# Perceiver layer on one core: x fetched ahead for four tiles, weight preparation of the self-attention laid out anew

## The chip, the cores and the metric

The kernel runs on one core of one Trainium2 chip. The metric is the device time of one execution in microseconds (us). Five engines work side by side and meet only through semaphores: PE (TensorE, matmuls; PEld is its weight load), DVE (VectorE), ACT (ScalarE), POOL (GpSimd) and SP (SyncE, which here only issues DMAs). Each engine runs its own instructions in the order in which the program gives them.

## What is computed

One layer over x (32 batches of 64 tokens of width 128, that is 2048 tokens): cross-attention with a context of 1601 rows for each batch, self-attention inside each batch, and a feed-forward part with rounded weights. Normalisations stand ahead of each.

```python
x = x + xattn(layernorm(x), ctx_1024, lens, Wq, Wk, Wv, Wo, q_norm_w, k_norm_w)   # 16 heads of 64, rms-normed q and k
x = x + attn(layernorm(x), w_qkv, w_out)      # 16 heads, causal mask, batches of 64 tokens
x = x + ffn(layernorm(x), w_gate, w_up, w_down)

def lpbq_dequant(w):                          # feed-forward weights: blocks of 32 columns
    s = max(max(abs(block)) / 7, 1e-12)
    return clip(round(block / s), -8, 7) * s
```

All of it is float32. Where the kernel needs more precision than PE's fast float32 form gives, it splits an operand into a high part (a copy in the fast form) and a low part (the original minus the copy) and runs three matmuls instead of one.

## The kernel before

Three stages follow each other, each a block of its own with a barrier in between: `cross_attention`, `self_attention`, `ffn`. They share one large buffer in SBUF, `arena`, of 26 slots of 1024 columns (`HL`). During cross-attention the slots hold scores (slots 0 to 12 for even batches, 13 to 25 for odd ones); `arena_views` names what lies there afterwards.

Cross-attention goes over 32 batches of 13 chunks (`NC`) of context rows, in steps `(p, c)`. Steps with `p` of 32 and 33 are the drain: no more keys and scores, only the shift, exponent and value sums of the last two batches. In the drain SP already fetches what the next stage reads: the sums of cross-attention, which went through DRAM as `u_transposed`, come back for the first six token tiles (`load_u_early`, `U_EARLY` = 6). Each such load waits on `shifted`, the count of chunks whose scores have been read, since it overwrites scores.

Self-attention works on 16 tiles of 128 tokens (two batches each). It is a software pipeline over steps `i` from -10 to 15 (`STEPS`), in which each engine has its own function `step(i)`; the order inside it is the order of the work:

- PE: `turn_p(i)`, `sum_heads(i + 10)` (64 matmuls, L1495, the cross-attention's output of tile i + 10 into the PSUM bank `work[0]`), `mix(i)`, `turn_y(i + 9)` (a transpose into `work[1]`), `project_qk` from step -5 on (L1535 to L1537, four groups of three matmuls into four banks, `tp[0]`, `tp[1]`, `work[0]`, `work[1]`), `project_v(i + 2)` from step -2 on (L1550 to L1552), `score(i + 2)` (L1566).
- DVE: `softmax_shift(i + 1)` (L1398, L1402, L1403), the addition of x to the sum of tile i + 10 (L1430, "the add" below) and its statistics (L1378 to L1380), `z_of(i - 1)`, `softmax_sums(i + 1)`, the low part of the transposed tile (`yT_lo`, L1441 and L1442), `normalise` of tile i + 10 (L1385 to L1388), a low part of `wvo2` in steps -9 to -6 (L1451), the rounding of a third of the feed-forward weights in steps -7, -6 and -5 (`quantize_weights`, L1169 to L1174, six instructions), and from step 0 on the residual `x2` (L1460, L1461).
- ACT: the rough root of the variance (Ln L1317, Exp L1319), the high part of the transposed tile (`yT_hi`, L1339 and L1340), the high part of a quarter of `wvo2` in steps -9 to -6 (L1343), then the evictions of the q, k and v banks (L1350, L1355).
- POOL: only the softmax's normalisation from step 0 on (L1311).

`wqkv`, the weights of q and k, 2048 columns, is split ahead of all steps: ACT writes `wqk_hi` in one instruction (L1366) after its table load (L1365), DVE then `wqk_lo` in one instruction (L1466). x comes by one DMA (L1285) that SP issues as the first thing of the block. The semaphores that matter below: `x_in` (x has landed), `summed` (PE has summed a tile), `added` (DVE has read `work[0]`; `sum_heads` of the next tile waits for it), `qk_saved` (ACT has evicted a bank; `sum_heads` waits for all but the last of the step before), `yT_lo_ready` (the fourth group of `project_qk` waits for it), `ffn_w_ready` (PE turns the feed-forward weights only after step 14).

## Time and profile before

| | |
|---|---|
| median of 3 runs | 2411.89 us (2410.63 to 2412.21) |
| the profiled execution's own time | 2413.2 us |
| its span, first to last instruction | 2411.4 us |
| mean granted clock of PE | 0.988 of full |
| PE, DVE, ACT, POOL busy | 96%, 87%, 57%, 62% of the span |
| self-attention's block begins | 2069.97 us |

The profile is of one execution. Its page gives shares over the whole span; the timeline gives each engine's instructions with start, duration and, in brackets, how long the engine had been idle before and what ended the wait. Cross-attention takes the first 2069 us, self-attention and the feed-forward part the last 341 us.

### The profile page before, as it was taken

The numbers are of one execution on the slowest core, as the hardware profiler recorded it, in microseconds if no ns is written. First come the engines' busy times: TensorE is split into PE (matmuls) and PEld (weight loads), VectorE is DVE, ScalarE is ACT, GpSimd is POOL, SyncE is SP. The second block draws the span as 40 slices with busy tenths as digits, with TensorE's granted clock in tenths as the row PEclk, the third lists the DMA queues.
The fourth block names the chain that finished last, engine by engine and source line by source line (L and its number), as shares of the span: only waits on it lengthen the run. The fifth ranks groups of instructions, "written<-read, shape, count | busy, mean of one in ns | idle before, by whom it ended". The sixth has DMA issues, their size and how long they took to land. (4 is left out here: it accounts for less than half of the span.)

```text
span 2411.4 us, 57394 instructions
## 1 busy us (share of the span) xinstructions
PE 2315.6 (96%) x16343; PEld 1958.9 (81%) x16343; DVE 2096.3 (87%) x3379; ACT 1364.6 (57%) x2591; POOL 1486.5 (62%) x1069
## 2 busy tenths in 40 slices
PE   7988999999999999999999999999999999899985
PEld 4666888888888888888888888888888888788743
DVE  8788999999999999999999999999999997558776
ACT  5744555555555555555555555555555554355646
POOL 3546777777777777777777777777777772001100
PEclk9999999999999999999999999999999999999987
DMA  3431222222222222222222222222222214331000
GB/s 101 185 93 46 53 54 54 54 54 54 54 54 54 53 53 53 53 54 54 54 55 57 57 54 54 54 54 53 53 53 53 53 38 138 131 106 37 2 1 18
DMA packets 441099, 145.04 MB, mean 60 GB/s; under 512 B 365344, under 2 KB 423616, under 8 KB 440896
## 3 DMA queue, kind: packets, MB, share of 16 engines
q1 hardware_dynamic: 440880, 143.50, 24.0%
q8 instruction: 49, 0.80, 0.1%
q10 hardware_dynamic: 144, 0.52, 0.1%
q14 instruction: 26, 0.21, 0.0%
HBM read 109.17 MB, written 34.73 MB: 60 GB/s over the span
## 5 line engine op out<-in xcount | busy, mean ns | idle before, releaser
L456 POOL TENSOR_TENSOR probs<-arena,best_all 128x1024 f32 (+2 forms) x397 | 943.4, 2376 | 422.6 <-DVE best L833 401.3
L1085 PEld LDWEIGHTS u_ps<-rows,probs 128*128 128x128 f32 x6656 | 802.6, 192 | 57.1 <-issue 16.8
L1085 PE MATMUL u_ps<-rows,probs 128*128 (+1 forms) x6656 | 814.4, 276 | 9.9 <-ACT probs L661 5.0
L818 DVE SCALAR_TENSOR_TENSOR arena<-s_ps,mask,rrms 128x512 f32 (+2 forms) x832 | 603.8, 727 | 117.9 <-PE s_ps L962 116.1
L661 ACT ACTIVATE probs<-probs 128x1024 f32<-128x1024 f32 (+1 forms) x416 | 440.8, 1061 | 415.2 <-POOL probs L456 401.4
L793 DVE TENSOR_REDUCE ssq<-squares 128x16 f32<-128x1024 f32 (+2 forms) x416 | 490.4, 1179 | 38.0 <-ACT squares L619 36.7
L619 ACT ACTIVATE squares<-k_ps 128x512 f32<-128x512 f32 (+1 forms) x832 | 451.2, 591 | 43.5 <-PE k_ps L962 23.5
L833 DVE TENSOR_TENSOR best<-best,arena 128x1024 f32<-128x1024 f32 (+1 forms) x352 | 446.1, 1267 | 0.4 <-issue 0.2
L960 PE MATMUL k_ps<-w_hi,cT_hi 128*128 128x512 f32 (+1 forms) x832 | 362.5, 436 | 4.8 <-ACT squares L619 4.8
L613 ACT ACTIVATE cT_hi<-cT 128x128 fp32r<-128x128 f32 (+1 forms) x416 | 129.2, 311 | 368.5 <-DVE cT L784 368.5
L960 PE MATMUL s_ps<-q_hi,cT_hi 128*128 (+2 forms) x832 | 330.5, 397 | 3.3 <-DVE arena L818 3.0
L962 PE MATMUL k_ps<-w_hi,cT_lo 128*128 128x512 f32 (+1 forms) x832 | 328.9, 395 | 0.0
L961 PE MATMUL k_ps<-w_lo,cT_hi 128*128 128x512 f32 (+1 forms) x832 | 327.7, 394 | 0.0
L962 PE MATMUL s_ps<-q_hi,cT_lo 128*128 (+2 forms) x832 | 327.1, 393 | 0.0
L961 PE MATMUL s_ps<-q_lo,cT_hi 128*128 (+2 forms) x832 | 327.1, 393 | 0.0
L498 POOL TENSOR_TENSOR cT_lo<-cT,cT_hi 128x128 fp32r<-128x128 f32 (+1 forms) x416 | 301.3, 724 | 37.0 <-ACT cT_hi L613 36.7
L960 PEld LDWEIGHTS s_ps<-q_hi,cT_hi 128*128 128x128 f32 (+1 forms) x832 | 153.8, 185 | 47.8 <-DVE arena L818 8.3
L962 PEld LDWEIGHTS s_ps<-q_hi,cT_lo 128*128 128x128 f32 (+1 forms) x832 | 153.1, 184 | 39.9
L962 PEld LDWEIGHTS k_ps<-w_hi,cT_lo 128*128 128x128 f32 (+1 forms) x832 | 153.1, 184 | 39.6
L961 PEld LDWEIGHTS s_ps<-q_lo,cT_hi 128*128 128x128 f32 (+1 forms) x832 | 153.5, 184 | 39.0
L960 PEld LDWEIGHTS k_ps<-w_hi,cT_hi 128*128 128x128 f32 (+1 forms) x832 | 154.8, 186 | 33.4 <-issue 9.1
L961 PEld LDWEIGHTS k_ps<-w_lo,cT_hi 128*128 128x128 f32 (+1 forms) x832 | 154.8, 186 | 19.8
(245 smaller groups left out, 2199.6 us busy)
## 6 DMA issues: line engine op xcount, KB each, us to landing
stage<-in_ctx SPq DMA_DIRECT2D x1536, 16.0 KB, 1.7
rows<-in_ctx SPq DMA_DIRECT2D x32, 768.0 KB
queries<-probs SPq DMA_DIRECT2D x16, 1024.0 KB, 4.0
q_plain<-queries SPq DMA_DIRECT2D x32, 512.0 KB, 3.3
best_all<-best_rows SPq DMA_DIRECT2D x31, 512.0 KB, 3.8
u_transposed<-uT_sb SPq DMA_DIRECT2D x124, 128.0 KB, 2.6
a_uT<-u_transposed SPq DMA_DIRECT2D x10, 1024.0 KB, 4.9
arena<-u_transposed SPq DMA_DIRECT2D x6, 1024.0 KB, 4.9
```

The source lines that it names most:

```text
L456: pool.tensor_tensor(probs[0:r, slot_of(c, PRING), :], scores_at(b, c), best_all[0:r, bass.ds((b % 2) * HL, HL)], ALU.subtract).then_inc(s ...
L498: pool.tensor_tensor(cT_lo[:, c, 0:r], cT[:, 0:r], cT_hi[:, c, 0:r], ALU.subtract).then_inc(lo_ready.sem, 1)
L613: act.activation(cT_hi[:, c, 0:rows_of(c)], cT[:, 0:rows_of(c)], ACT.Copy).then_inc(hi_ready.sem, 1)
L619: act.activation(squares[0:rows_of(c), half(h)], k_ps[h][0:rows_of(c), :], ACT.Square).then_inc(squared.sem, 1)
L661: act.activation(tile, tile, ACT.Exp).then_inc(probs_ready.sem, 1)
L793: dve.tensor_reduce(ssq[0:r, c * H:(c + 1) * H], squares[0:r, :].rearrange("p (h d) -> p h d", d=HD)[:, :, 0:width], AX_X, ALU.add).then_i ...
L818: dve.scalar_tensor_tensor(out=scores_at(p, c, h * HALF, HALF).rearrange("p (h l) -> p h l", l=L), in0=s_ps[h][0:r, :].rearrange("p (h l) ...
L833: dve.tensor_tensor(best[0:r, :], so_far, scores_at(p, c), ALU.max).then_inc(kept.sem, 1)
L960: pe.matmul(out, cT_hi[:, c, 0:r], hi, start=True, stop=False)
L961: pe.matmul(out, cT_hi[:, c, 0:r], lo, start=False, stop=False)
L962: return pe.matmul(out, cT_lo[:, c, 0:r], hi, start=False, stop=True)
L1085: last = pe.matmul(u_ps[g // 3][:, at:at + UW], probs[0:r, s, g * P:(g + 1) * P], rows, start=(c == 0 and g % 3 == 0), stop=(c == NC - 1), ...
```

## The change

Three things are changed.

1. The first four tiles of x (256 KB) are fetched in cross-attention's drain, at step (32, 8), into slot 12 of `arena` (`load_x_early`, on SP, ahead of the first `load_u_early`). The load in self-attention brings the other twelve. DVE's add takes x from the arena for the tiles 0 to 3.
2. `wqkv` is split in four parts of 512 columns, one in each of the steps -10 to -7, at the place in the step where parts of `wvo2` stood; those parts now stand in steps -6 to -3.
3. `quantize_weights` moves from the steps -7, -6, -5 to the steps 0, 1, 2, and to the end of the step.

```diff
@@ arena_views @@
+X_EARLY = 4   # "x": at(12, 1)[:, 0:X_EARLY * D]
@@ cross_attention, sync @@
+            def load_x_early():
+                sp.wait_ge(shifted.sem, shifted.ended((B - 1) * NC - 1))
+                sp.dma_start(w_now["x"].rearrange("p (t d) -> p t d", d=D),
+                             x.rearrange("b l d -> (b l) d")[0:X_EARLY * P, :].rearrange("(t p) d -> p t d", p=P)
+                             ).then_inc(x_early_in, 16)
...
+                if draining(p) and p == B and c == 8:
+                    load_x_early()
                 if draining(p) and (p - B) * NC + c in range(9, 9 + 2 * U_EARLY, 2):
                     load_u_early(((p - B) * NC + c - 9) // 2)
@@ self_attention, sync @@
-            sp.dma_start(x1[:, :].rearrange("p (t d) -> p t d", d=D),
-                         x.rearrange("b l d -> (b l) d").rearrange("(t p) d -> p t d", p=P)).then_inc(x_in, 16)
+            sp.dma_start(x1[:, X_EARLY * D:].rearrange("p (t d) -> p t d", d=D),
+                         x.rearrange("b l d -> (b l) d")[X_EARLY * P:, :].rearrange("(t p) d -> p t d", p=P)).then_inc(x_in, 16)
@@ self_attention, scalar @@
-                if -9 <= i < -5:
-                    part = half(i + 9)
+                if i < -SUM_AHEAD + 4:
+                    part = half(i + SUM_AHEAD)
+                    act.activation(wqk_hi[:, part], w["wqkv"][:, part], ACT.Copy).then_inc(w_hi_ready, 1)
+                if -6 <= i < -2:
+                    part = half(i + 6)
                     act.activation(wvo2_hi[:, part], w["wvo2"][:, part], ACT.Copy).then_inc(wvo2_hi_ready, 1)
...
-            act.activation(wqk_hi[:, :], w["wqkv"][:, 0:2 * HL], ACT.Copy).then_inc(w_hi_ready, 1)
@@ self_attention, vector, step @@
                     if t == 0:
+                        dve.wait_ge(x_early_in, 16)
+                    if t == X_EARLY:
                         dve.wait_ge(x_in, 16)
                     dve.wait_ge(summed, t + 1)
-                    link(dve.tensor_tensor(x1[:, cols(t)], work[0][:, 0:D], x1[:, cols(t)], ALU.add))
+                    source = w["x"] if t < X_EARLY else x1
+                    link(dve.tensor_tensor(x1[:, cols(t)], work[0][:, 0:D], source[:, cols(t)], ALU.add))
...
-                if -9 <= i < -5:
-                    part = half(i + 9)
-                    dve.wait_ge(wvo2_hi_ready, i + 10)
+                if i < -SUM_AHEAD + 4:
+                    part = half(i + SUM_AHEAD)
+                    dve.wait_ge(w_hi_ready, i + SUM_AHEAD + 1)
+                    dve.tensor_tensor(wqk_lo[:, part], w["wqkv"][:, part], wqk_hi[:, part], ALU.subtract).then_inc(w_ready, 1)
+                if -6 <= i < -2:
+                    part = half(i + 6)
+                    dve.wait_ge(wvo2_hi_ready, i + 7)
...
-                if -7 <= i < -4:
-                    if i == -7:
-                        dve.wait_ge(ffn_w_in, 48)
-                    quantize_weights(dve, link, ffn_w, ws, i + 7, ffn_w_ready)
...
+                if 0 <= i < 3:
+                    if i == 0:
+                        dve.wait_ge(ffn_w_in, 48)
+                    quantize_weights(dve, link, ffn_w, ws, i, ffn_w_ready)
...
-            dve.wait_ge(w_hi_ready, 1)
-            dve.tensor_tensor(wqk_lo[:, :], w["wqkv"][:, 0:2 * HL], wqk_hi[:, :], ALU.subtract).then_inc(w_ready, 1)
@@ self_attention, tensor, project_qk @@
-                pe.wait_ge(w_ready, 1)
+                pe.wait_ge(w_ready, 4)
```

The order on the engines shows it in two places. The lines of the changed kernel stand some ten further on (L1385 before is L1396 after). First ACT, at the start of self-attention's block, before:

```order
L1365 ACT_TABLE_LOAD
L1366 ACTIVATE a_wqk_hi<-arena 128x2048
L1317 ACTIVATE a_y_stat<-a_y_stat 128x1
L1319 ACTIVATE a_y_stat<-a_y_stat 128x1
L1317 ACTIVATE a_y_stat<-a_y_stat 128x1
L1319 ACTIVATE a_y_stat<-a_y_stat 128x1
```

ACT at the same place, after:

```order
L1377 ACT_TABLE_LOAD
L1326 ACTIVATE a_y_stat<-a_y_stat 128x1
L1328 ACTIVATE a_y_stat<-a_y_stat 128x1
L1352 ACTIVATE a_wqk_hi<-arena 128x512
L1326 ACTIVATE a_y_stat<-a_y_stat 128x1
L1328 ACTIVATE a_y_stat<-a_y_stat 128x1
```

The one split of 2048 columns has gone from ahead of step -10, and a quarter of it stands behind that step's Ln and Exp. ACT in step -4, before (`a_tp` and `a_work` are the banks that it evicts for `project_qk`):

```order
L1317 ACTIVATE a_y_stat<-a_y_stat 128x1
L1319 ACTIVATE a_y_stat<-a_y_stat 128x1
L1339 ACTIVATE a_yT_hi<-a_work 128x128
L1340 ACTIVATE a_yT_hi<-a_work 128x64
L1350 ACTIVATE arena<-a_tp 128x512 x2
L1350 ACTIVATE arena<-a_work 128x512 x2
```

ACT in step -4, after:

```order
L1326 ACTIVATE a_y_stat<-a_y_stat 128x1
L1328 ACTIVATE a_y_stat<-a_y_stat 128x1
L1348 ACTIVATE a_yT_hi<-a_work 128x128
L1349 ACTIVATE a_yT_hi<-a_work 128x64
L1355 ACTIVATE a_wvo_hi<-arena 128x512
L1362 ACTIVATE arena<-a_tp 128x512 x2
L1362 ACTIVATE arena<-a_work 128x512 x2
```

A part of `wvo2` (named `a_wvo_hi` here) now stands ahead of the evictions, in this step and in steps -5 and -3. Last DVE, from the end of step 1 into step 2, after (`a_z_stat` ends step 1, `a_sc` begins `softmax_shift`); before, L1398 follows on L1380 at once:

```order
L1391 TENSOR_SCALAR a_z_stat<-a_z_stat 128x1
L1178 TENSOR_REDUCE a_ws<-ffn_w 128x12
L1179 TENSOR_SCALAR a_ws<-a_ws 128x12
L1180 RECIPROCAL a_ws<-a_ws 128x12
L1181 TENSOR_TENSOR ffn_w<-ffn_w,a_ws 128x384
L1182 TENSOR_SCALAR ffn_w<-ffn_w 128x384
L1183 TENSOR_TENSOR ffn_w<-ffn_w,a_ws 128x384
L1409 SCALAR_TENSOR_TENSOR a_p_odd<-a_sc,a_seen 128x8x64 x2
```

Six instructions stand between the last of the step and the next step's softmax, where none stood.

## Rows read from the trace of the kernel before

**Rows 1.** The page, busy time of the engines over the span.
```profile
PE 2315.6 (96%) x16343; PEld 1958.9 (81%) x16343; DVE 2096.3 (87%) x3379; ACT 1364.6 (57%) x2591; POOL 1486.5 (62%) x1069
```
**Rows 2.** Timeline of PE, `sum_heads`: start, duration, line, tile, idle before, releaser.
```profile
2070.27 3.71 PE L1495 MATMUL a_work<-arena 128*64 128x128 f32 x64 [1.48 <-PEq L221]
2077.07 3.71 PE L1495 MATMUL a_work<-arena 128*64 128x128 f32 x64 [3.08 <-DVEq L1431]
...
2081.31 3.71 PE L1495 MATMUL a_work<-arena 128*64 128x128 f32 x64 [0.27 <-DVEq L1431]
...
2089.80 3.71 PE L1495 MATMUL a_work<-arena 128*64 128x128 f32 x64 [0.27 <-DVEq L1431]
...
2096.02 5.38 PE L1495 MATMUL a_work<-arena 128*64 128x128 f32 x64 [2.24 <-DVEq L1431]
...
2105.35 3.71 PE L1495 MATMUL a_work<-arena,a_uT 128*64 128x128 f32 x64 [0.24 <-ACT arena L1350]
...
2112.72 3.71 PE L1495 MATMUL a_work<-arena,a_uT 128*64 128x128 f32 x64 [0.24 <-ACT arena L1350]
```
**Rows 3.** Timeline of DVE, steps -10 to -6.
```profile
2073.21 2.29 DVE L1466 TENSOR_TENSOR a_wqk_lo<-arena,a_wqk_hi 128x2048 fp32r<-128x2048 f32 x1 [5.63 <-ACT a_wqk_hi L1366]
2076.57 0.29 DVE L1430 TENSOR_TENSOR x_then_z<-a_work,x_then_z 128x128 f32<-128x128 f32 x1 [1.07 <-DMA x_then_z<-in_x]
...
2078.22 0.16 DVE L1385 TENSOR_TENSOR a_y_stat<-a_y_stat 128x1 f32<-128x1 f32 x1 [0.50 <-ACT a_y_stat L1319]
...
2092.41 0.68 DVE L1451 TENSOR_TENSOR a_wvo_lo<-arena,a_wvo_hi 128x512 fp32r<-128x512 f32 x1
2093.01 0.54 DVE L1169 TENSOR_REDUCE a_ws<-ffn_w 128x12 f32<-128x384 f32 x1
...
2095.53 0.28 DVE L1430 TENSOR_TENSOR x_then_z<-a_work,x_then_z 128x128 f32<-128x128 f32 x1
```
**Rows 4.** PE's granted clock in two stretches: us, PE busy, PEclk, DMA share, GB/s.
```profile
2074.00:2077.00 3.00, 0.00 (x0) 1.00 1.05 330
...
2096.00:2100.00 4.00, 3.98 (x43) 0.57 0.01 4
```
**Rows 5.** Timeline of SP's DMA issues, drain and start of self-attention.
```profile
2015.57 4.02 SPq L427 DMA_DIRECT2D arena<-in_L_attn_w_out  x1
2034.38 5.29 SPq L126 DMA_DIRECT2D arena<-u_transposed  x2
...
2070.05 0.85 SPq L1285 DMA_DIRECT2D x_then_z<-in_x  x1
```
**Rows 6.** Timeline of ACT, step -9 and step -4.
```profile
2082.61 0.63 ACT L1343 ACTIVATE a_wvo_hi<-arena 128x512 fp32r<-128x512 f32 x1
...
2110.89 1.09 ACT L1350 ACTIVATE arena<-a_tp 128x512 f32<-128x512 f32 x2
2111.84 1.27 ACT L1350 ACTIVATE arena<-a_work 128x512 f32<-128x512 f32 x2
```
**Rows 7.** Timeline of DVE, end of step 0 into step 1.
```profile
2153.97 0.15 DVE L1380 TENSOR_SCALAR a_z_stat<-a_z_stat 128x1 f32<-128x1 f32 x1
2156.22 1.29 DVE L1398 SCALAR_TENSOR_TENSOR arena<-a_sc,a_seen 128x512 f32<-128x512 f32 x2 [2.09 <-PE a_sc L1566]
...
2164.71 1.81 DVE L1385 TENSOR_TENSOR a_y_stat<-a_y_stat 128x1 f32<-128x1 f32 x1
```
**Rows 8.** Timeline of DVE, end of step 1 into step 2.
```profile
2168.52 0.15 DVE L1380 TENSOR_SCALAR a_z_stat<-a_z_stat 128x1 f32<-128x1 f32 x1
2169.77 1.29 DVE L1398 SCALAR_TENSOR_TENSOR a_p_odd<-a_sc,a_seen 128x512 f32<-128x512 f32 x2 [1.09 <-PE a_sc L1566]
...
2174.36 0.29 DVE L1430 TENSOR_TENSOR x_then_z<-a_work,x_then_z 128x128 f32<-128x128 f32 x1 [0.79 <-PE a_work L1495]
```
**Rows 9.** Timeline of PE's weight loads, fourth group of `project_qk` in step 2.
```profile
2178.40 0.19 PEld L1535 LDWEIGHTS a_work<-a_yT_hi,a_wqk_hi 128*128 128x128 f32 x1 [0.28 <-DVE a_yT_lo L1442]
```
**Rows 10.** Timeline of POOL, step 1.
```profile
2164.60 1.91 POOL L1311 TENSOR_TENSOR arena<-arena,a_inv 128x1024 f32<-128x1024 f32 x1 [12.64 <-DVE a_inv L1410]
```

More of the change, by code:

```diff
@@ L116, in arena_views @@
     return {"wqkv": at(0, 3), "wv": at(3, 1), "wo": at(4, 1), "wout": at(5, 1), "wvo": at(6, 2), "wvo2": at(8, 2),
-            "wvT": at(10, 1), "wv2T": at(11, 1), "qk": [at(10, 8), at(18, 8)], "v2": [at(0, 2), at(2, 2)],
+            "wvT": at(10, 1), "wv2T": at(11, 1), "x": at(12, 1)[:, 0:X_EARLY * D], "qk": [at(10, 8), at(18, 8)], "v2": [at(0, 2), at(2, 2)],
             "pT": at(4, 1), "p": at(5, 1), "uT": [at(NC + 2 * t, 2) for t in range(U_EARLY)]}
 U_EARLY = 6
+X_EARLY = 4
 def load_u(sp, dest, ut, t, done):
@@ L206, in cross_attention @@
 def cross_attention(nc, sem, ident, x, ctx_in, Wq, Wk, q_norm_w, k_norm_w, lens, qs, best_rows, ut_out,
-                    arena, Wv, Wo, w_qkv, w_out, u_early_in):
+                    arena, Wv, Wo, w_qkv, w_out, u_early_in, x_early_in):
     RING, PRING = 4, 3
@@ L1185, in upto, with self_attention @@
     return max(0, min(step + ahead + 1, most))
-def self_attention(nc, sem, ident, arena, x2, z, z_peak, ffn_w, wT, wdT, x, ut, u_early_in, w_gate, w_up, w_down):
+def self_attention(nc, sem, ident, arena, x2, z, z_peak, ffn_w, wT, wdT, x, ut, u_early_in, x_early_in, w_gate, w_up, w_down):
     with ExitStack() as ctx:
@@ L1934, in perceiver_layer @@
         arena = ctx.enter_context(nc.sbuf_tensor("arena", [P, 2 * NC * HL], F32))
-        u_early_in = sem("u_early_in")
+        u_early_in, x_early_in = sem("u_early_in"), sem("x_early_in")
         cross_attention(nc, sem, ident, x, ctx_in, xWq, xWk, q_norm_w, k_norm_w, lens, qs, best_rows, ut,
-                        arena, xWv, xWo, w_qkv, w_out, u_early_in)
+                        arena, xWv, xWo, w_qkv, w_out, u_early_in, x_early_in)
         x2 = ctx.enter_context(nc.sbuf_tensor("x2", [P, TILES * D], F32))
@@ L1943, in perceiver_layer @@
         wdT = ctx.enter_context(nc.sbuf_tensor("ffn_wdT", [P, FF], F32))
-        self_attention(nc, sem, ident, arena, x2, z, z_peak, ffn_w, wT, wdT, x, ut, u_early_in, w_gate, w_up, w_down)
+        self_attention(nc, sem, ident, arena, x2, z, z_peak, ffn_w, wT, wdT, x, ut, u_early_in, x_early_in, w_gate, w_up, w_down)
         ffn(nc, sem, ident, arena, x2, z, z_peak, wT, wdT, out)
```

## The prediction

> **What bounds the kernel now.** I read the page first. PE is busy in 96% of the span and no other engine over 87% [rows 1], so a microsecond is to be had only where PE waits, or runs at its low clock. The change touches nothing in cross-attention but one DMA. So the next view is the timeline of PE at the start of self-attention, and there the row of `sum_heads`, once in each step [rows 2]. Its start times give the step lengths. The reader is to see three kinds. Between 2077.07 and 2081.31 lie 4.24 us: that is a step in which only the sum, the add and one transpose go round (the next steps have the same bracket, 0.27 us for DVE to free the bank). From 2105.35 to 2112.72 it is 7.37 us, with q and k projected as well. And three intervals are longer than their kind: 2070.27 to 2077.07 (6.80), 2089.80 to 2096.02 (6.22), 2096.02 to 2105.35 (9.33).
>
> What made them long is in DVE's rows [rows 3]. The first add was ready when the sum ended, at 2070.27 + 3.71 = 2073.98, but DVE was in the split of 2048 columns until 2075.50, and then waited 1.07 us more for x. Step -6's add began at 2095.53, though its sum ended at 2089.80 + 3.71 = 2093.51: from 2093.01 on DVE rounded a third of the feed-forward weights, 2.52 us. PE stood 2.24 us for it, and the sum after that took 5.38 us instead of 3.71. In that stretch the granted clock was 0.57 of full, so mostly the lower level of 1.2 GHz, after PE had done nothing from 2093.78 to 2096.02 [rows 2, 4]. The 3.08 us in which PE stood at 2074 left the clock at 1.00 [rows 4].
>
> **The change part by part.**
>
> *x fetched early, `wqkv` split in parts.* These belong together: either alone leaves the other's lateness. Both gone, the add follows the sum at once, and the next sum 0.50 us after the add (2076.57 to 2077.07 [rows 2, 3]): the interval of 6.80 becomes one of 4.24, as the next, and 2.56 us are gained. With x alone it would be 1.07 us, since DVE's split ended at 2075.50. The early DMA costs nothing that I can find: SP issues its last weight load in the drain at 2015.57 for 4.02 us and then nothing until 2034.38 [rows 5]; the x load stands between them and waits for a count of `shifted` that is two lower than the one at 2034.38. The full load took from 2070.05 to 2076.57 to land; a quarter of it, issued 36 us or more ahead of its use, is there. The twelve tiles left are needed at step -6, some 20 us after their issue. If that cover were gone, the price would be the 1.07 us of before.
>
> The parts of `wqkv` take the place that parts of `wvo2` had in steps -9 to -7, with the same size (0.68 us on DVE, 0.63 us on ACT [rows 3, 6]), and those steps ran at 4.24 us. In step -10 DVE has the time between its normalisation and the next add. Four instructions cost more than one: 4 x 0.68 = 2.72 us against 2.29 on DVE, work that lies in DVE's idle time. The Trainium skill, "VectorE: DVE Perf Modes", in its section on the TRN2 errata, says that each instruction of VectorE or ScalarE that reads SBUF pays a fixed latency, ScalarE's being 224 cycles at 1.2 GHz, so small tiles pay it again and again; that speaks against this split. By the page, three more instructions would be 3 x 0.19 = 0.56 us on ACT (an estimate), and if they lay on the path the gain would be 0.6 us less. The rows of DVE bear out an extra (0.43 us); whether it is paid, the wait decides and not the rule.
>
> *Weight rounding out of steps -7 to -5.* The interval of 6.22 becomes 4.24: 1.98 us. That of 9.33 becomes 7.37: 1.96 us, of which 5.38 - 3.71 = 1.67 is the clock and 0.29 the second third of the weights in step -6's DVE. The last third, in step -5, was hidden. After the change PE's longest wait in this stretch is about 0.5 us, so I expect no half clock here. Sum of the gains: 2.56 + 1.98 + 1.96 = 6.50 us.
>
> *Parts of `wvo2` into steps -6 to -3.* From step -5 on ACT evicts four banks in each step, and the next sum starts when it has evicted the third: that is the releaser in PE's bracket (0.24 us <- ACT L1350 [rows 2]). A part of `wvo2` now stands right ahead of these evictions. One takes 0.63 us; two neighbours on ACT overlap by 0.14 (1.09 us from 2110.89, next at 2111.84 [rows 6]), so 0.49 us later each time. The sum of step -4 starts only 0.24 us after PE's own end as the bracket has it, and is already late: any delay of ACT passes on in full. Steps -5, -4 and -3: 3 x 0.49 = 1.47 us lost. Bounds: 0 if ACT has slack that I don't see, 3 x 0.63 = 1.89. I take 1.47.
>
> *Weight rounding in steps 0, 1, 2.* 2.52 us each at the end of DVE's step. Queued behind it is `softmax_shift`, then the add of the next step; behind those `yT_lo`, for which PE's fourth group waits (0.28 us already in step 2 [rows 9]). DVE's cover is its two idle times. After step 0 they are 2.09 us ahead of the softmax and then a wait for PE's sum in the same step, as the 0.79 us in the later row: 2.88 against 2.52, hidden [rows 7, 8]. After step 1 they are 1.09 + 0.79 = 1.88 us [rows 8]: 0.64 us are left, less 0.08 for each of the two places where DVE's neighbours overlap (2092.41 + 0.68 against 2093.01 [rows 3]): 0.48. The same again after step 2, whose rows repeat step 1's. Lost: 0.96 us; bounds 0 and 2 x 0.64 = 1.28. Nothing else is late: PE turns these weights only after step 14.
>
> *The sum.* 6.50 - 1.47 - 0.96 = 4.07 us. The profiled execution took 2413.2 us, which gives 2409.1; its time is 1.3 above the median of the runs, 2411.89, and from that the forecast is **2407.8 us**, 0.17% less.
>
> **The rivals.**
>
> *The evictions hide the parts of `wvo2`* (1.47 not paid), or the unprofiled runs of before also lose clock after the 3.08 us wait, as they do after the 2.24 us wait (another 1.67 gained). For: a wait of 3.08 is longer than one of 2.24, and only the latter was followed by a half clock, so chance has a part in it. Against the first: PE's bracket names ACT. Either gives some 5.6 us: 2406.2.
>
> *The clock term is no gain*: the runs timed without a profile may lose none there. 4.07 - 1.67 = 2.40: 2409.5.
>
> *x comes no earlier* (the change doesn't do what it says): if the drain's load were held behind something on SP's queue until the first sum has ended, 1.07 to 2.56 us stay. 2410.4 with the latter. Against: SP's gap from 2019.59 to 2034.38.
>
> *Slower: DVE becomes the bound in steps 0 to 2.* If DVE's idle times there are not cover, because each wait moves with PE (a later softmax makes PE late, which makes PE's score late, for which the next softmax waits), all of 3 x 2.52 = 7.56 us is paid: 6.50 - 1.47 - 7.56 = -2.53, 2414.4. If PE, standing 2.5 us each time, also drops to the lower clock, as it did after 2.24 us, 3 x 1.67 come on top: 2419.4. It decides from 1.88 us of cover down to nothing; the time is above before's once more than 5.0 of the 7.56 us are exposed. For: DVE is busy 87% and PE already waits on `yT_lo`. Against: the brackets, which say that DVE waited for PE twice in each step.
>
> *Slower: the port.* DVE's L1385, one column, took 1.81 us where it ran beside POOL's L1311 (from 2164.60, 1.91 us), and 0.16 elsewhere [rows 3, 7, 10]. Two of the six rounding instructions read two tensors in SBUF as it does. If each third fell beside POOL, up to 1.65 x 3 = 4.95 us more: -0.9, 2412.8. Against: POOL ends at 2166.51, and the rounding starts no earlier than 2168.6. The Trainium skill, "SBUF — State Buffer", section "Who interferes with whom", says that a VectorE instruction with two SBUF inputs and a GpSimd instruction that reads SBUF lock each other out for a whole instruction; by that rule, too, only an overlap in time would cost.
>
> **How the numbers follow.** Forecast, with 2406.9 to 2409.0 as its own range: 0.52. Hidden evictions or more clock: 0.24. No clock gain: 0.13. x no earlier: 0.03. DVE the bound: 0.06 (0.03 of it beyond 0.2%). Port: 0.02. The range of 8 in 10 reaches from 2405.8, past the second case, to 2410.2, past the third. A measurement of this kernel tells about 0.2% from no change, 4.8 us, so "faster" begins below 2407.1. It has the second case and a quarter of the first: 0.37. Slower: 0.03. Within 0.2%: the rest, 0.60.
>
> **What would show it.** The sums of steps -10 to -5 at intervals of 4.24, with no bracket over 0.6 us and a granted clock of 1.00 at all of them. Then 7.86 us three times in place of 7.37, with ACT as releaser. Step 2's fourth group of `project_qk` later by 0.48, and step 3's again, and steps 1 and 4 as before. The weight rounding at 2.52 us a third, none of it stretched. The forecast fails if the sum of step -5 begins later than about 2091.6 (2070.27 + 5 x 4.24 = 2091.5), if the steps -5 to -3 take 7.37, or if steps 2 and 3 lengthen by more than 0.64 us each.

## The result, and the profile after

The changed kernel takes **2403.95 us** (median of 9 runs, 2401.72 to 2406.28), the kernel before on the same chip 2410.53 us (9 runs, 2407.53 to 2414.95). The ratio is 0.9972 with a 95% interval of 0.9964 to 0.9980, so it is 0.28% faster. I had forecast 2407.8 us, with 2405.8 to 2410.2 as the range and "within 0.2%" as the likeliest outcome: the time lies below the range. Two later measurements of the same kernel gave 0.9979 [0.9970, 0.9987] and 0.9976 [0.9967, 0.9985]: 0.21% and 0.24%, with intervals that reach to less than 0.2%.

The page after differs little from the one before [rows 1]: PE is busy 5.1 us less in a span that is 8.5 us shorter.

```profile
span 2402.9 us, 57401 instructions
...
PE 2310.5 (96%) x16343; PEld 1955.8 (81%) x16343; DVE 2094.6 (87%) x3382; ACT 1368.2 (57%) x2594; POOL 1491.6 (62%) x1069
```

The rows that answer to [rows 2] are the timeline of PE after, again `sum_heads`, steps -10 to -2 (start, duration, line, tiles, idle before and its releaser):

```profile
2065.04 3.71 PE L1511 MATMUL a_work<-arena 128*64 128x128 f32 x64 [1.48 <-PEq L222]
2069.37 3.71 PE L1511 MATMUL a_work<-arena 128*64 128x128 f32 x64 [0.61 <-DVEq L1445]
2073.61 3.71 PE L1511 MATMUL a_work<-arena 128*64 128x128 f32 x64 [0.27 <-DVEq L1445]
...
2086.42 3.71 PE L1511 MATMUL a_work<-arena 128*64 128x128 f32 x64 [0.34 <-DVEq L1445]
2094.30 3.71 PE L1511 MATMUL a_work<-arena,a_uT 128*64 128x128 f32 x64 [0.75 <-ACT arena L1362]
2102.18 3.71 PE L1511 MATMUL a_work<-arena,a_uT 128*64 128x128 f32 x64 [0.77 <-ACT arena L1362]
2110.07 3.71 PE L1511 MATMUL a_work<-arena,a_uT 128*64 128x128 f32 x64 [0.75 <-ACT arena L1362]
```

The reader is to see three things. The brackets of 3.08 and 2.24 us are gone, and every sum takes 3.71 us. From the first sum to step -5's it is 21.38 us, where it was 2096.02 - 2070.27 = 25.75. And from there each step takes 7.88 us instead of 7.37, with a bracket of 0.75 in place of 0.24 and ACT as the releaser. Why ACT, its timeline in step -5 shows: the part of `wvo2` stands right ahead of the four evictions, which begin 0.53 us after it.

```profile
2091.95 0.63 ACT L1355 ACTIVATE a_wvo_hi<-arena 128x512 fp32r<-128x512 f32 x1
2092.48 1.09 ACT L1362 ACTIVATE arena<-a_tp 128x512 f32<-128x512 f32 x2
2093.43 1.11 ACT L1362 ACTIVATE arena<-a_work 128x512 f32<-128x512 f32 x2
```

DVE after, in three places. The first add follows the sum at once. At the end of step 0 the rounding leaves 0.46 us of waiting ahead of the add: hidden. At the end of step 1 neither the softmax (2161.11) nor the add (2164.82) has a bracket any more, where [rows 8] had 1.09 and 0.79: the cover is used up.

```profile
2068.87 0.29 DVE L1444 TENSOR_TENSOR x_then_z<-a_work,arena 128x128 f32<-128x128 f32 x1 [6.52 <-PE a_work L1511]
...
2150.83 0.29 DVE L1444 TENSOR_TENSOR x_then_z<-a_work,x_then_z 128x128 f32<-128x128 f32 x1 [0.46 <-PE a_work L1511]
...
2160.63 0.56 DVE L1183 TENSOR_TENSOR ffn_w<-ffn_w,a_ws 128x384 f32<-128x384 f32 x1
2161.11 1.28 DVE L1409 SCALAR_TENSOR_TENSOR a_p_odd<-a_sc,a_seen 128x512 f32<-128x512 f32 x2
...
2164.82 0.28 DVE L1444 TENSOR_TENSOR x_then_z<-a_work,x_then_z 128x128 f32<-128x128 f32 x1
```

And x is there for the first add, since SP issued its load 46 us earlier (SP's timeline):

```profile
2023.06 0.37 SPq L403 DMA_DIRECT2D arena<-in_x  x1
```

To add it up I use one mark in each later step, PE's turn of y (a matmul of `ident` and `a_y`), counted from the start of self-attention (ACT's table load: 2069.97 before, 2064.75 after). In step 6 it is this row before:

```profile
2227.20 0.33 PE L1521 MATMUL a_work<-ident,a_y 128*128 128x128 f32 x1
```

And this one after:

```profile
2218.03 0.33 PE L1537 MATMUL a_work<-ident,a_y 128*128 128x128 f32 x1
```

From self-attention's start, the marks of steps 0, 2, 3, 4 and 6 before: 79.25, 106.18, 119.76, 133.32, 157.23. After: 74.48, 101.39, 115.41, 129.39, 153.28. So the lead is 4.8 us up to step 2, 4.35 in step 3, 3.93 in step 4, and 3.95 at the end. That is close to the 4.07 of the forecast's sum. The spans differ by 8.5 us and the medians by 6.6. The experiments are about both halves: whether the terms of the 4 us are what I took them for, and where the rest is.

### The profile page after: what moved, and what is told of

Read it like the earlier page. It is cut to its first block and busy times, and to the rows that moved or that the text cites. A ratio compares the mean times of both kernels' runs of the same rounds, so it can differ in the third digit from the quotient of the medians.

```text
span 2402.9 us, 57401 instructions
## 1 busy us (share of the span) xinstructions
PE 2310.5 (96%) x16343; PEld 1955.8 (81%) x16343; DVE 2094.6 (87%) x3382; ACT 1368.2 (57%) x2594; POOL 1491.6 (62%) x1069
```

## The experiments

**The same kernels again.** More traces of both, since one execution shows one pattern of the clock. The first pair:

> The kernel before, unchanged, for a second trace. The two traces so far differ by 8.5 us in the span: 5.2 us lie ahead of self-attention's block (it begins at 2069.97 and at 2064.75), in code that the change hardly touches, and there the trace of before has stretches at half clock near 27 and 128 us that the trace after lacks. Theory A (clock by chance): which waits of PE end in a half-clock stretch differs from execution to execution, so this second trace of the same program may begin the block anywhere from 2064 to 2070 us, and its region from there to the span's end stays near 341.4 us, up or down 1.7 us for each half-clock stretch more or less. Theory B (the program sets it): the block begins within 0.5 us of 2069.97 again and the same two stretches are there. Its time against before: 1.000 within 0.1% by both.

> The changed kernel, unchanged, for a second trace and five more timed rounds. Theory A (clock by chance): the block may begin anywhere from 2064 to 2070 us; its region up to the span's end is 338.2 us within 1.7; and the time is nearer to 0.9983 of before (my 4.07 us) than the 0.9972 of the first comparison. Theory B (the program sets it): the block begins at 2064.75 within 0.5 and the time is 0.9972 again, 6.6 us less.

Before: 2410.78 us, ratio 1.0004 [0.9994, 1.0014]. After: 2404.53, 0.9979 [0.9970, 0.9987]. Self-attention began at 2064.25 in this trace of before, 5.7 us earlier than in the first, so theory B (the program sets it) is wrong for the place of the block; after's began at 2064.09. The second trace of the kernel before shows what the first did not, the half clock behind *both* waits (timeline of PE):

```profile
2064.55 3.71 PE L1495 MATMUL a_work<-arena 128*64 128x128 f32 x64 [1.48 <-PEq L221]
2071.28 5.38 PE L1495 MATMUL a_work<-arena 128*64 128x128 f32 x64 [3.01 <-DVEq L1431]
2077.19 3.71 PE L1495 MATMUL a_work<-arena 128*64 128x128 f32 x64 [0.27 <-DVEq L1431]
...
2091.89 5.38 PE L1495 MATMUL a_work<-arena 128*64 128x128 f32 x64 [2.24 <-DVEq L1431]
```

The granted clock there, in three stretches (us, busy time of PE, PEld, DVE, ACT and POOL, PEclk, DMA share, GB/s):

```profile
2068.00:2071.00 3.00, 0.26 (x6) 0.02 (x1) 2.00 (x2) 0.00 (x0) 0.00 (x0) 1.00 1.06 320
2071.00:2076.00 5.00, 4.72 (x56) 4.75 (x58) 1.53 (x8) 0.41 (x2) 0.00 (x0) 0.66 1.04 392
2091.00:2096.00 5.00, 4.11 (x49) 4.13 (x50) 3.82 (x15) 1.21 (x5) 0.00 (x0) 0.70 0.01 3
```

The sum behind the 3.01 us wait took 5.38 us, with a mean clock of 0.66 from 2071 to 2076, where [rows 4] had 1.00 in the wait and [rows 2] a sum of 3.71. Two further traces of before:

> The kernel before, unchanged, one more trace. Of its two so far one had a half-clock stretch behind the 3.08 us wait, and both had one behind the 2.24 us wait. Theory C: the sum of step -5 takes 5.38 us again; that of step -9 either 3.71 or 5.38; the region from the block's begin to the span's end is 341.4 or 343.9 accordingly.

> The same, once more: with the other three traces it says how often the 3.08 us wait is followed by a half-clock stretch. If it is in none of the new two, the clock behind the first wait explains at most a quarter of 1.67 us of the gap between the forecast and the measurement; if in both, three quarters.

One showed it behind the second wait alone (2410.49 us), the other behind both (2408.88 us).

**Halves of the change.** `x_only` has the early x and leaves `wqkv`, `wvo2` and the rounding as before, `quant_only` moves the rounding alone. The core of each:

```diff
+                if draining(p) and p == B and c == 8:
+                    load_x_early()
...
+                    source = w["x"] if t < X_EARLY else x1
+                    link(dve.tensor_tensor(x1[:, cols(t)], work[0][:, 0:D], source[:, cols(t)], ALU.add))
```


```diff
-                if -7 <= i < -4:
-                    if i == -7:
-                        dve.wait_ge(ffn_w_in, 48)
-                    quantize_weights(dve, link, ffn_w, ws, i + 7, ffn_w_ready)
...
+                if 0 <= i < 3:
+                    if i == 0:
+                        dve.wait_ge(ffn_w_in, 48)
+                    quantize_weights(dve, link, ffn_w, ws, i, ffn_w_ready)
```

> The kernel before with the early x load alone; the split of the q and k weights and the weight rounding stay where they were. By my sum the first add is then ready when DVE's split of 2048 columns ends, 5.5 us after the block's begin, instead of 6.6: the sum of step -9 starts 1.07 us earlier (6.03 us after the block's begin instead of 7.10), everything behind it the same, 0.04% of the time. If the drain's extra DMA changes cross-attention (rival), the block begins elsewhere than in the second trace of before by more than chance, and the time moves by more than 2 us.

> The kernel before with the weight rounding alone moved to the steps 0 to 2; x and the split as before. By my sum: intervals of sum_heads from step -6 to -5 4.24 us instead of 6.22, from -5 to -4 7.37 instead of 9.33 (1.67 of it the half-clock stretch, which should be gone), less 2 x 0.48 us in steps 2 and 3 in place of it: 2.98 us less in all, 0.12%. Rival (DVE bounds steps 0 to 2): each of these steps lengthens by up to 2.5 us, and the time is 3.6 us above before. Rival (clock): the wait of 3.08 us at the block's start is still there and may now be the one that is followed by a half-clock stretch, which gives 1.7 us back.

`x_only`: 2406.9 us, 0.9988 [0.9979, 0.9998], wide enough for 0.5 to 5.1 us; its turn of y in step 6 stands 155.93 us into self-attention, 1.3 less than before's. `quant_only`: 2406.6, 0.9983 [0.9971, 0.9996]; 153.90, 3.3 less. Forecast for the two: 1.07 and 1.98 + 1.96 - 0.96 = 2.98. The first wait is what each leaves (PE, `x_only` and then `quant_only`), and in neither trace did a half clock follow it:

```profile
2070.69 3.71 PE L1507 MATMUL a_work<-arena 128*64 128x128 f32 x64 [1.92 <-DVEq L1443]
```

```profile
2071.43 3.71 PE L1496 MATMUL a_work<-arena 128*64 128x128 f32 x64 [2.92 <-DVEq L1431]
```

Behind the second wait `x_only` has the half clock as before:

```profile
2089.64 5.38 PE L1507 MATMUL a_work<-arena 128*64 128x128 f32 x64 [2.24 <-DVEq L1443]
```

**The clock by itself.** To take the half clock away and leave the waits, PE multiplies something useless while it waits (the product goes to a bank that is free there). The first version was mis-sized:

```diff
+                for n in range({1: 40, 5: 28}.get(t, 0)):
+                    pe.matmul(sc[0][0:L, 0:D], w["uT"][t - 1][:, 0:L], w["wvo"][:, 0:D], start=True, stop=True)
```

> The kernel before with matmuls added whose result nobody reads: 40 of the size of sum_heads' own right after the first sum (into a bank that is free then), 28 more ahead of the sum of step -5, each batch issued before the wait for DVE's add. They fill 2.3 of the 3.08 us and 1.6 of the 2.24 us in which PE stands; the waits themselves and all other work stay. Theory C (the waits cost twice: the waiting, and a half-clock stretch of 3.4 us behind each, 1.67 us a time, behind the first only in some executions): no half-clock stretch behind either wait, both sums after them take 3.71 us, the region from the block's begin to the span's end is 339.8 us (341.45 less 1.67) against 341.45 and 343.9 in the two traces of before, and the time 2 to 3.3 us less than before. Rival (the missing 2 us of the forecast are outside this stretch): 1.7 us less or nothing, and sum lengths as in before.

2416.09 us, 1.0024 [1.0014, 1.0034]: slower. No half clock followed, but the filler took much longer than the wait, so PE came late by itself:

```profile
2067.72 8.79 PE L1490 MATMUL a_sc<-arena 128*64 128x128 f32 x79
2076.34 0.27 PE L1490 MATMUL a_sc<-arena 128*64 128x128 f32 x1
2080.66 3.71 PE L1497 MATMUL a_work<-arena 128*64 128x128 f32 x64 [0.29 <-DVEq L1431]
```

It tells nothing of the question. The second version has fewer calls and alternates between the two halves of the bank's partitions, as the kernel's own sums do:

```diff
-                for n in range({1: 40, 5: 28}.get(t, 0)):
-                    pe.matmul(sc[0][0:L, 0:D], w["uT"][t - 1][:, 0:L], w["wvo"][:, 0:D], start=True, stop=True)
+                for n in range({1: 22, 5: 15}.get(t, 0)):
+                    b = n % 2
+                    pe.matmul(sc[0][b * L:(b + 1) * L, 0:D], w["uT"][t - 1][:, b * HL:b * HL + L], w["wvo"][:, 0:D],
+                              start=True, stop=True)
```

> The first attempt at filling PE's waits with matmuls whose result nobody reads made the waits longer (the 40 came as 80 instructions of 110 ns, 8.8 us, all into the same 64 rows of the bank), though no half-clock stretch followed. Here 22 and 15 of them, alternating between the two halves of the bank as sum_heads does, which runs at 58 ns an instruction: 2.5 us into the wait of 3.08, 1.7 us into that of 2.24. Theory C (each wait costs a half-clock stretch of 1.67 us on top): sums of steps -9 and -5 take 3.71 us, turn_y of step 6 comes 155.6 us after the block's begin (157.23 in the first trace of before, 158.76 in the second), time 2 to 3.3 us less than before. Rival (the clock is no part of the gain): the time is that of before within 1 us.

2409.44 us, 0.9994 [0.9985, 1.0004]: no difference that can be told. PE's timeline has both fillers, both sums at full clock, and then the interval to step -4's sum:

```profile
2071.11 2.60 PE L1491 MATMUL a_sc<-arena 128*64 128x128 f32 x44
2074.45 3.71 PE L1499 MATMUL a_work<-arena 128*64 128x128 f32 x64 [0.74 <-DVEq L1431]
...
2091.09 1.96 PE L1491 MATMUL a_sc<-arena 128*64 128x128 f32 x30
2093.40 3.71 PE L1499 MATMUL a_work<-arena 128*64 128x128 f32 x64 [0.34 <-DVEq L1431]
...
2099.52 0.50 PE L1539 MATMUL a_work<-a_yT_hi,a_wqk_hi 128*128 128x512 f32 x1 [0.75 <-DVEq L1431]
...
2101.52 0.50 PE L1539 MATMUL a_work<-a_yT_hi,a_wqk_hi 128*128 128x512 f32 x1 [1.04 <-DVE a_yT_lo L1442]
...
2102.73 3.71 PE L1499 MATMUL a_work<-arena,a_uT 128*64 128x128 f32 x64 [0.25 <-ACT arena L1350]
```

This is the surprise of the case. From 2093.40 to 2102.73 it is 9.33 us, just as in [rows 2], although the sum was 1.67 us shorter. PE now waits 0.75 and 1.04 us for DVE inside the step. DVE's rows say what DVE was at:

```profile
2098.64 0.56 DVE L1174 TENSOR_TENSOR ffn_w<-ffn_w,a_ws 128x384 f32<-128x384 f32 x1
2099.12 0.28 DVE L1430 TENSOR_TENSOR x_then_z<-a_work,x_then_z 128x128 f32<-128x128 f32 x1
```

The add has no bracket, since DVE came straight from the second third of the rounding; the sum had ended at 2093.40 + 3.71 = 2097.11. In the kernel before, that sum ended at 2096.02 + 5.38 = 2101.40, and DVE's rows there are these:

```profile
2101.26 0.56 DVE L1174 TENSOR_TENSOR ffn_w<-ffn_w,a_ws 128x384 f32<-128x384 f32 x1
2101.74 0.28 DVE L1430 TENSOR_TENSOR x_then_z<-a_work,x_then_z 128x128 f32<-128x128 f32 x1
```

Again no bracket: the rounding and the long sum ended together. From the sum's start to the add it is 5.72 us in both kernels (2093.40 to 2099.12, 2096.02 to 2101.74), as long as DVE needs for what lies between. The half clock behind the second wait lay under DVE's rounding and cost nothing.

**The two losses taken out.** `evict_first` puts ACT's part of `wvo2` behind the four evictions; `quant_early` does the rounding in steps -5, -4 and -3, where DVE waits 4 us for PE's sum; `both_hidden` does both.

```diff
-                if -6 <= i < -2:
-                    part = half(i + 6)
-                    act.activation(wvo2_hi[:, part], w["wvo2"][:, part], ACT.Copy).then_inc(wvo2_hi_ready, 1)
                 j, r = qk_part(i)
                 if 0 <= j < QK_PARTS:
...
+                if -6 <= i < -2:
+                    part = half(i + 6)
+                    act.activation(wvo2_hi[:, part], w["wvo2"][:, part], ACT.Copy).then_inc(wvo2_hi_ready, 1)
```

```diff
+                if -5 <= i < -2:
+                    if i == -5:
+                        dve.wait_ge(ffn_w_in, 48)
+                    quantize_weights(dve, link, ffn_w, ws, i + 5, ffn_w_ready)
                 if -6 <= i < -2:
                     part = half(i + 6)
...
-                if 0 <= i < 3:
-                    if i == 0:
-                        dve.wait_ge(ffn_w_in, 48)
-                    quantize_weights(dve, link, ffn_w, ws, i, ffn_w_ready)
```

> The changed kernel with ACT's high part of wvo2 moved behind the step's evictions of the q and k banks in steps -5 to -3. By my sum these three steps take 7.37 us instead of 7.88, 1.5 us less in all than the changed kernel. Rival (DVE's low part, which now waits for a later high part, delays the add): no gain or less than 0.5 us.

> The changed kernel with the weight rounding in steps -5, -4 and -3 instead of 0, 1 and 2, ahead of DVE's low part of wvo2. DVE is idle 4.1 us in each of these steps in the changed kernel's trace, and the rounding takes 2.5: by my sum it is hidden entirely, and steps 2 and 3 are back to 13.55 us: 0.9 us less than the changed kernel, turn_y of step 4 at 128.5 us after the block's begin instead of 129.4. Rival (the rounding makes the next add late): the intervals of the sums in steps -5 to -3 grow above 7.9 us.

> Both of the above edits at once: 1.5 + 0.9 = 2.4 us less than the changed kernel, 2402.2 us against some 2404.6, 0.34% less than before. Rival: with the steps at 7.37 us and ACT's high part late, DVE has the rounding, the low part and the add to fit, and the add becomes late by up to 0.5 us in a step: 1 to 1.5 us less only.

Against before: 2403.94 us, 0.9971 [0.9959, 0.9983]; 2404.48, 0.9973 [0.9961, 0.9984]; and **2401.6, 0.9958 [0.9944, 0.9972]**. The turn of y in step 6 stands at 151.79, 152.34 and 150.86 us, against 153.28 after: 1.49, 0.94 and 2.42 us earlier. My terms were 1.47, 0.96 and their sum 2.43. PE in `evict_first`, the sums of steps -4 and -3: 7.36 us apart again, and the bracket is back at 0.24.

```profile
2092.66 3.71 PE L1511 MATMUL a_work<-arena,a_uT 128*64 128x128 f32 x64 [0.23 <-ACT arena L1359]
2100.02 3.71 PE L1511 MATMUL a_work<-arena,a_uT 128*64 128x128 f32 x64 [0.24 <-ACT arena L1359]
```

DVE in `quant_early`: the last of a third, and still 1.57 us of waiting ahead of the add.

```profile
2097.28 0.56 DVE L1183 TENSOR_TENSOR ffn_w<-ffn_w,a_ws 128x384 f32<-128x384 f32 x1
2100.01 0.29 DVE L1444 TENSOR_TENSOR x_then_z<-a_work,x_then_z 128x128 f32<-128x128 f32 x1 [1.57 <-PE a_work L1511]
```

`both_hidden` is the fastest of all that ran (five runs). The medians of `evict_first` and `quant_early` do not show their 1.5 and 0.9 us against the changed kernel (2403.95 to 2405.34 in three measurements): that is below what the times can tell, and the traces alone bear it.

**The change without the early x.**

```diff
-                if draining(p) and p == B and c == 8:
-                    load_x_early()
...
-                        dve.wait_ge(x_early_in, 16)
-                    if t == X_EARLY:
                         dve.wait_ge(x_in, 16)
...
-                    source = w["x"] if t < X_EARLY else x1
-                    link(dve.tensor_tensor(x1[:, cols(t)], work[0][:, 0:D], source[:, cols(t)], ALU.add))
+                    link(dve.tensor_tensor(x1[:, cols(t)], work[0][:, 0:D], x1[:, cols(t)], ALU.add))
```

> The changed kernel with x as before: one load of 16 tiles at the block's start, nothing fetched in the drain; the splits and the weight rounding as changed. The first add then waits for x, 6.6 us after the block's begin, and the sum of step -9 starts at 7.1 instead of 4.62: 2.5 us more than the changed kernel, and 1.67 us more in those executions in which a half-clock stretch follows that wait. Rival (the drain's DMA itself moved cross-attention): 5 us or more.

2408.17 us, 0.9990 [0.9981, 0.9999]. The wait is back at full length, and with it the half clock (PE's timeline):

```profile
2074.19 5.00 PE L1506 MATMUL a_work<-arena 128*64 128x128 f32 x64 [3.28 <-DVEq L1440]
2079.72 3.71 PE L1506 MATMUL a_work<-arena 128*64 128x128 f32 x64 [0.28 <-DVEq L1440]
```

The clock behind it, in the columns given above:

```profile
2074.00:2080.00 6.00, 5.54 (x71) 5.23 (x72) 2.65 (x10) 0.93 (x3) 0.00 (x0) 0.76 1.04 369
```

The turn of y in step 6 is at 157.13, 3.85 us behind the changed kernel's: 2.56 of the wait, as the forecast had it, and 5.00 - 3.71 = 1.29 of the clock. Splitting the weights without the early x gains nothing at that place: DVE waits for x instead of for its own split.

**Where the rest of the 6 us is.** Four more traces, one of them timed:

> The changed kernel once more, with its time. In the traces so far the stretch that the change touches (from the store of u in cross-attention's drain that precedes the weight loads, to the turn of y in step 6) is 216.1 to 216.5 us long in four traces of before and 212.2 to 212.3 in two of after: 4.0 us. The timed runs say some 6.1. Theory A: the 2 us between them are chance, made by half-clock stretches of the first 2005 us, which the change does not touch; then this kernel's drain store lies between 2005.2 and 2008.4 over several traces, as in the other kernels, and its time comes out near 2405 to 2406 against 2410.5. Theory B: the change shortens something ahead of the drain as well; then the store is at 2005.2 to 2005.7 in every trace of after, and the time stays at 2404.

> One more trace of the changed kernel. Both theories: the stretch from the drain's store to step 6 takes 212.2 us where one half-clock stretch falls into it, and 211.0 where none does (30.9 instead of 32.2 us from that store to the next). Theory A: the store at any place from 2005.2 to 2008.4; theory B: at 2005.2 to 2005.7.

> The same once more. Theory A: the drain's store between 2005.2 and 2008.4; theory B: at 2005.2 to 2005.7. If three new traces of after all lie under 2005.8, chance becomes unlikely.

> One more trace of the kernel before. Expected by both theories: 216.1 us from the drain's store to step 6 with a half-clock stretch in the drain, 216.5 with one behind the first wait of 3.0 us, and one of the two in every trace. The drain's store between 2005.2 and 2011.0, as in the four traces so far.

The timed one: 2405.34 us against 2411.23, 0.9976 [0.9967, 0.9985]. The drain's store stood at 2006.16, 2006.52 and 2006.31 in the three traces of after: not at 2005.7 or less, so theory B falls as it was put. Theory A is left, though the five stores of after lie closer together (2005.2 to 2006.5) than the 2005.2 to 2008.4 that it allowed. The new trace of before missed its expectation of 216.1 or 216.5 us, as two half-clock stretches that cost time fell into it: after a wait of 3.43 us its sum took 6.39, at a clock of 0.54 (PE's timeline, then the clock).

```profile
2073.02 6.39 PE L1495 MATMUL a_work<-arena 128*64 128x128 f32 x64 [3.43 <-DVEq L1431]
```

```profile
2073.00:2079.00 6.00, 5.98 (x60) 6.00 (x62) 1.43 (x7) 0.41 (x2) 0.00 (x0) 0.54 0.97 343
```

It had lost clock in the drain as well: there its two stores of u are 32.23 us apart (SP's timeline).

```profile
2006.58 2.82 SPq L388 DMA_DIRECT2D u_transposed<-uT_sb  x4
2038.81 2.78 SPq L388 DMA_DIRECT2D u_transposed<-uT_sb  x4
```

In `after_trace5`, which shows no half clock anywhere in this stretch, they are 30.93 us apart:

```profile
2006.31 2.81 SPq L389 DMA_DIRECT2D u_transposed<-uT_sb  x4
2023.65 0.37 SPq L403 DMA_DIRECT2D arena<-in_x  x1
2037.24 2.79 SPq L389 DMA_DIRECT2D u_transposed<-uT_sb  x4
```

Measured from the first of these stores (S) to the turn of y in step 6 (T), the traces fall into order. The fourth column says where the half clock was, that behind the 2.24 us wait left out, since it costs nothing; the fifth takes its price off: 1.24 in the drain between the stores (32.17 - 30.93), 1.1 at the drain's end (212.18 - 211.06), and behind the first wait what the sum took beyond 3.71. `before_warm` is not in the table, as its fillers made PE late by themselves. What "drain's end" means, the clock of `after_trace4` shows, in the columns given above; `after_trace5` had 1.00 in the same stretch:

```profile
2059.00:2062.00 3.00, 3.00 (x32) 3.00 (x32) 1.57 (x3) 0.00 (x0) 0.00 (x0) 0.52 0.98 403
```

| trace | S | S to T | half clock | without it |
|---|---|---|---|---|
| before | 2011.03 | 216.17 | drain | 214.9 |
| before_again | 2006.55 | 216.46 | first wait | 214.8 |
| before_trace3 | 2008.08 | 216.08 | drain | 214.8 |
| before_trace4 | 2005.42 | 216.46 | first wait | 214.8 |
| before_trace5 | 2006.58 | 219.22 | drain, first wait | 215.3 |
| before_warm2 | 2008.40 | 216.01 | drain's end | 214.9 |
| x_only | 2007.06 | 213.63 | none | 213.6 |
| no_x | 2007.94 | 216.09 | drain's end, first wait | 213.7 |
| quant_only | 2006.80 | 211.61 | none | 211.6 |
| after | 2005.71 | 212.32 | drain | 211.1 |
| after_again | 2005.17 | 212.18 | drain's end | 211.1 |
| after_trace3 | 2006.16 | 212.26 | drain | 211.0 |
| after_trace4 | 2006.52 | 212.18 | drain's end | 211.1 |
| after_trace5 | 2006.31 | 211.06 | none | 211.1 |
| evict_first | 2005.90 | 209.51 | none | 209.5 |
| quant_early | 2007.73 | 211.32 | drain's end | 210.2 |
| both_hidden | 2007.07 | 209.81 | drain | 208.6 |

The last column is what an edit does apart from the clock, and there the change is worth 3.9 us (mean of the five traces of before 214.93, of the five of after 211.06). The third is what an execution pays: 216.9 us on average in five traces of before, 212.0 in five of after, 4.9 us.

## Why the prediction was wrong

**The gains of the first steps** (2.56 for x and `wqkv`, 1.98 and 1.96 for the rounding). Their sizes hold: the interval of 6.80 became 4.33 (4.24 forecast), that of 6.22 became 4.32, that of 9.33 became 7.88, which is 7.37 and ACT's 0.51. Taken alone, x gained 1.3 (1.07 forecast), and the x that `no_x` lacks 2.56. But the *cause* that I gave for 1.67 of the 1.96 does not hold by itself. I put it down to the half clock; `before_warm2` took the half clock away and gained nothing, since the second third of the rounding held DVE as long. Nor would that third alone have given much: the long sum ended at 2101.40, 0.34 us ahead of the add. The 1.96 us are there only when both go, and the change takes both, as the first third made the wait in front of the half clock. I had looked at the row of the long sum and not asked when DVE would have been ready without it. That the 1.96 came out right in spite of this is luck: the change happens to take both. An engineer who had only kept PE warm would have been 1.67 us out, and the rival "no clock gain" was no rival: an execution of before without that half clock has the same interval of 9.33 us, and so the same 1.96 to gain.

**The split instructions.** The Trainium skill, "VectorE: DVE Perf Modes", in its section on the TRN2 errata, has each instruction pay its fixed latency, and my estimate from the page was 0.56 us more on ACT. The trace agrees: on ACT four parts took 4 x 0.63 = 2.52 us where one of 2048 columns took 1.91, an extra of 0.61. The cost lay in ACT's idle time: the intervals beside the parts of steps -9 to -7 stayed at 4.24 and 4.25.

**The parts of `wvo2` ahead of the evictions.** Right: 3 x 0.51 lost against 3 x 0.49, and `evict_first` gives 1.49 back. That rules out that half of the rival at 2406.2 us which had them hidden.

**The rounding in steps 0 to 2.** Right, and a little over-sized: 0.44 and 0.42 us lost after steps 1 and 2 against 0.48 each, none after step 0; `quant_early` gives back 0.94. DVE did not become the bound, and the one-column instruction beside POOL's took 1.81 us as before, with no rounding next to it.

**The clock behind the first wait: the step that failed.** I argued from one trace that 3.08 us "left the clock at 1.00", and put the term at nothing. In five traces of before it did so twice; three times the next sum ran at half clock, at 1.67, 1.67 and 2.68 us, the last with a wait 0.35 longer. It came in `no_x` too. It was among the rivals ("another 1.67"), but as all or nothing, sharing a chance of 0.24 with another case, while it should have been a term of the sum with its share of the executions. Its mean is 1.2 us. Not all of that is net: the half clock fell in the drain or at its end in four of five traces of after as well, and the means of S to T give 4.9 in place of 3.9, so about 1.

**The anchor.** I took 4.07 from the median of three runs, 2411.89. Nine runs gave 2410.53, and 110 over all measurements 2410.6. So 1.4 us of the 3.85 by which the forecast missed are no effect of the change. With about 1 us for the clock term, some 1.5 us of the miss are left.

**What stays open.** The times say 6.7, 5.1 and 5.8 us (from the three ratios), the traces 4.9 for the stretch, which lies inside each of the three intervals (4.8 to 8.7, 3.1 to 7.2, 3.6 to 8.0). The mean spans of the five and five traces differ by 6.3: 1.6 of it ahead of S, where the change does nothing, and -0.2 behind T. S lay between 2005.4 and 2011.0 in before and 2005.2 and 2006.5 in after, but at 2005.9 to 2007.7 in the four other kernels with after's cross-attention, and at 2007.9 in `no_x`, whose program is after's as far as S. Over all traces the mean is 2007.3 in eight with before's cross-attention and 2006.6 in ten with after's or `no_x`'s. I take that for chance, and have not shown that it is: no experiment made S come early or late. A timed run tells only its mean clock. Runs of before at a printed 0.991, 0.990 and 0.989 took 2406.3, 2408.0 and 2410.1 us on average, runs of after 2403.4, 2405.4 and 2406.6. At equal printed clock the change is worth 2.6 to 3.5 us. That takes off too much: the half clock behind the 2.24 us wait is in every trace of before, costs no time and still lowers the mean clock, by 0.0007 (an estimate: half of 3.4 us, twice the 1.67, in 2411), which at some 2 us for each 0.001 is 1.4 us. With these it is 4.0 to 4.9, and the rest is that before's executions have the lower clock more often; the printed clock does not say where.

**The range.** Its lower end, 2405.8, lay 6.1 under the anchor, just past the second case (2406.2). With the anchor's own scatter of 1.4 and a half clock that can cost 2.68, it should have reached to 2411.89 - 4.07 - 1.4 - 2.68 = 2403.7.

## What to carry to other kernels

A stretch at the lower clock in one trace is a draw: look at two or three executions of the same kernel before you price it or leave it out, and give it its share of the executions as a term. Before you count a slow stretch as a gain, ask when the next engine would have been ready without it; where both end together, removing one of them alone gains next to nothing (0 and 0.34 us here). And an instruction that is moved goes to where its engine waits longest, behind what others wait for: the same change with ACT's part behind its evictions and the rounding in DVE's 4 us waits was 2.4 us better in the trace and the fastest kernel here.

## What the runs showed of the hardware

Small matmuls that all read the same operands and write the same half of a bank's partitions were slow, at a granted clock of 1.00: 79 of them in 8.79 us, 111 ns each. Where 44 alternated between the halves of the bank and of the first operand they took 2.60 us, 59 ns each, as the kernel's sums do (64 in 3.71 us, 58 ns). Which of the two alternations makes the difference no run separates.

The half clock does not follow a wait by its length alone. Behind 2.23 to 2.24 us it came in six of six traces (five of before and `x_only`), behind 3.0 to 3.4 us in four of six (before and `no_x`), behind 1.92 and 2.92 us not in the one trace of each. In both versions with a filler it came behind neither wait.
